# A graph-attention kernel: the verdict on its fast path is awaited inside one block, with TensorE's rarely used code laid out ahead of its last instructions

## What was changed

The second block is gone. The general path's code becomes five functions that the engines' parts of the first block call at their own ends. `if_general` begins with `eng.wait_ge(verdict, 14)`, so each engine waits for the verdict by itself and there is no barrier between the fast path and the load of `flag`; the barrier at the end of the one block that remains, and SP's wait for the stores ahead of it, stay. For ACT, DVE, POOL and SP the general code stands where it stood, behind the branch, which jumps over it. For TensorE the order in the program becomes: fast path, an unconditional jump to `pe_tail`, the general code (`pe_general`, which ends in a jump to `pe_end`), then `pe_tail` with the verdict's matmul, its wait, the load of `flag` and the branch back to `pe_general` or on to `pe_end`, which follows at once. The code of the general path itself is unaltered, and so are the fast path's instructions.

```diff
+        def if_general(eng):
+
+            eng.wait_ge(verdict, 14)
+            return eng.If(eng.value_load(flag[0:1, 0:1]) != 0)
+
+        def tensor_general(pe):
+            made = [0]
...
+        def sync_general(sp):
+            with if_general(sp):
+                for q in range(2):
+                    sp.wait_ge(stored[q], 16 * G)
...
+                sp.wait_ge(g_loaded, 64)
+            for q in range(2):
+                sp.wait_ge(stored[q], 16 * G)
...
                 for g in range(G - 2, G):
                     store(g, 0)
                     store(g, 1)
+                sync_general(sp)
...
                     finish(g, 0)
                     finish(g, 1)
+                gpsimd_general(pool)
...
                 ins.then_inc(out_scaled, 1)
+                scalar_general(act)
...
                 nc.vector.tensor_scalar(flag[:, :], ps_row[0:1, 0:1], total, None, ALU.not_equal).then_inc(verdict, 1)
-                dve.wait_ge(verdict, 14)
+                vector_general(dve)
...
                 last_sums()
+
+                before = nc.cur_bb
+                pe.br("pe_tail")
+                nc.switch_bb("pe_general", parent=before)
+                tensor_general(pe)
+                pe.br("pe_end")
+                nc.switch_bb("pe_tail", parent=before)
                 pe.wait_ge(verdict, 13)
                 nc.tensor.matmul(ps_row[0:1, 0:1], held[:, :], ones[:, 0:1], start=True,
                                  stop=True).then_inc(verdict_pe, 1)
-        with nc.Block() as block:
-            @block.tensor
-            def _(pe):
-                with if_general(pe):
-                    made = [0]
...
+                pe.wait_ge(verdict, 14)
+                pe.br_cond(pe.value_load(flag[0:1, 0:1]) != 0, "pe_general", "pe_end")
+                nc.switch_bb("pe_end", parent=before)
```

More of the change, by code:

```diff
@@ L246, in quad_tiles @@
             return slice(Q * i, Q * (i + 1))
+        QW = Q * P
+        xhat_t = a8[:, :, :, :].rearrange("p k r n -> p (k r n)").bitcast(F32)
+        wq, wk, w_t, q_cur = (x_tr[:, 0, n * P:(n + 1) * P] for n in range(4))
+        u2_rep = x_tr[:, 1, 0:P]
+        s_cur = sb("s_cur", [P, 1])
+        s_col = sb("s_col", [P, T])
+        neg_max = sb("neg_max", [P, 1])
+        row_sum = sb("row_sum", [P, 1])
+        a_row = a_sb[:, 0, :]
+        scores_row = a_sb[:, 1, :].bitcast(F32)
+        k_t = a_sb[:, 2, :].bitcast(F32)
@@ new lines, in graph_layers @@
+        q_t = a_sb[:, 3, :].bitcast(F32)
+        pairs_flat = e_sb[:, :, :].rearrange("p n c -> p (n c)")
+        p_t = pairs_flat[:, 0:N]
+        mask = pairs_flat[:, N:2 * N]
+        values = f_parts[:, :, :, :].rearrange("p a t d -> p (a t d)").bitcast(F32).rearrange("p (t d) -> p t d", d=D)
+        yg, yg2 = y[:, 0, :], y[:, 1, :]
+        g_loaded = sem("g_loaded")
+        g_made = sem("g_made")
+        g_kept = sem("g_kept")
+        g_small = sem("g_small")
+        g_adj = [sem(f"g_adj{n}") for n in range(2)]
@@ new lines, in graph_layers @@
+        g_query = [sem(f"g_query{n}") for n in range(2)]
+        g_prod = [sem(f"g_prod{n}") for n in range(2)]
+        g_vec = [sem(f"g_vec{n}") for n in range(2)]
+        g_exp = [sem(f"g_exp{n}") for n in range(2)]
+        g_pt = [sem(f"g_pt{n}") for n in range(2)]
+        g_pt_kept = [sem(f"g_pt_kept{n}") for n in range(2)]
+        g_sums = [sem(f"g_sums{n}") for n in range(2)]
+        g_rstd = [sem(f"g_rstd{n}") for n in range(2)]
+        g_stored = sem("g_stored")
+        KEPT = [4 * QUADS, 7 * QUADS]
@@ new lines, in scalar_general, with keep, keep_all, cols @@
+        def scalar_general(act):
+            with if_general(act):
+                kept = [0]
+                def keep(dst):
+                    kept[0] += 1
+                    act.wait_ge(g_made, kept[0])
+                    nc.scalar.copy(dst, bank[0][:, :]).then_inc(g_kept, 1)
+                def keep_all(dst):
+                    for i in range(QUADS):
+                        keep(dst(i))
+                def cols(buf):
+                    return lambda i: buf[:, i * QW:(i + 1) * QW]
+                def by_tile(buf):
+                    return lambda i: buf[:, Q * i:Q * (i + 1), :].rearrange("p q d -> p (q d)")
+                def tiles(n):
+                    with act.Fori(0, T) as t:
+                        act.dma_start(a_row, adj[bass.ds(t * P, P), :]).then_inc(g_adj[n], 16)
+                        act.wait_ge(g_vec[n], ROWS[n] * t + SCORED[n])
+                        nc.scalar.activation(scores_row, scores_row, ACT.Exp,
+                                             accum_out=row_sum[:, :]).then_inc(g_exp[n], 1)
+                        for c in range(QUADS):
+                            act.wait_ge(g_pt[n], QUADS * t + c + 1)
+                            nc.scalar.copy(p_t[:, c * QW:(c + 1) * QW], bank[c][:, :]).then_inc(g_pt_kept[n], 1)
+                        act.wait_ge(g_vec[n], ROWS[n] * (t + 1))
+                        if n == 1:
+                            act.dma_start(out_nat[:, bass.ds(t, 1), :], out_sb[:, 0:1, :]).then_inc(g_stored, 16)
+                            act.wait_ge(g_stored, 16 * (t + 1))
+                keep_all(cols(xhat_t))
+                keep_all(cols(q_t))
+                keep_all(cols(k_t))
+                keep_all(by_tile(values))
+                assert kept[0] == KEPT[0]
+                tiles(0)
+                keep_all(cols(xhat_t))
+                keep_all(cols(k_t))
+                keep_all(by_tile(values))
+                tiles(1)
@@ new lines, in sync_general @@
+        def sync_general(sp):
+            with if_general(sp):
+                for q in range(2):
+                    sp.wait_ge(stored[q], 16 * G)
+                sp.dma_start(wq, Wq).then_inc(g_loaded, 16)
+                sp.dma_start(wk, Wk).then_inc(g_loaded, 16)
+                sp.dma_start(x_sb[:, :, :], x_nat).then_inc(g_loaded, 16)
+                sp.dma_start(w_t, W.rearrange("o d -> d o"), allow_slow_non_contiguous=True).then_inc(g_loaded, 16)
+                sp.wait_ge(g_loaded, 64)
+            for q in range(2):
+                sp.wait_ge(stored[q], 16 * G)
@@ L942, in _ @@
                                  stop=True).then_inc(verdict_pe, 1)
[L945 to L975, removed]
```

324 lines of the change are left out of this document (134 added, 190 removed).

## The program it belongs to

```python
# layer 0: dot-product attention, with a mask
S = Q @ K.T                                   # Q = X@Wq, K = X@Wk, V = X@Wv
P = softmax(S + mask(A + I), axis=1);  x = layernorm(x + P @ V)
# layer 1: additive attention
h = x @ W.T + b_W
e = (h @ a1)[:, None] + (h @ a2)[None, :] + b_a[0];  e = where(e > 0, e, 0.2 * e)
scores = where(A > 0, e, -9e15)
x = layernorm(x + softmax(scores, axis=1) @ h)
```

## Baseline

| what | value |
|---|---|
| median of 3 runs | 266.54 us (266.38 to 266.73) |
| the profiled execution's own time | 265.94 us |
| span of the program's instructions in it | 264.1 us |
| PE busy (share of the span) | 234.8 us (89%) |
| DVE busy | 194.9 us (74%) |
| ACT busy | 149.3 us (57%) |
| POOL busy | 55.6 us (21%) |
| granted TensorE clock, mean | 0.974 |

### Profiler output for the unedited kernel

How to read it: one execution, slowest core, us unless ns; L and a number is a source line. 1 busy time by engine, 2 the same in 40 slices (tenths; PEclk the granted TensorE clock), 3 DMA queues, 4 the chain that set the end, 5 groups by cost and what they waited for, 6 DMA issues and landing times.

```text
span 264.1 us, 3966 instructions
## 1 busy us (share of the span) xinstructions
PE 234.8 (89%) x1493; PEld 131.5 (50%) x1493; DVE 194.9 (74%) x304; ACT 149.3 (57%) x182; POOL 55.6 (21%) x77
## 2 busy tenths in 40 slices
PE   2083998799999999999999999999999999999950
PEld 2082855445545544545555555555555555555520
DVE  1038394999999997797877777979777779798150
ACT  2055499878757997545089976450899762010031
POOL 2008233877662000000330000003300000033030
PEclk9999599999999999999999999999999999999995
DMA  5999989999999999999949999997399300010011
GB/s 157 316 396 387 354 196 394 387 385 386 386 389 384 387 384 387 386 385 387 348 105 282 398 396 387 387 386 293 87 288 386 122 0 0 2 40 11 32 40 45
DMA packets 40954, 71.74 MB, mean 272 GB/s; under 512 B 5859, under 2 KB 6116, under 8 KB 40932
## 3 DMA queue, kind: packets, MB, share of 16 engines
q1 hardware_dynamic: 40644, 71.33, 75.8%
q10 hardware_dynamic: 288, 0.13, 0.2%
HBM read 69.36 MB, written 2.10 MB: 271 GB/s over the span
## 4 chain that ended last, share of the span: by engine, by line
issue 42%; PE 22%; POOL 5%; ACT 1%; DVE 1%; POOLq 0%; ACTq 0%; DVEq 0%
PE banks L865 17%; PE banks L839 3%; POOL out_sb L367 2%; POOL frstd L360 2%; ACT a L425 1%; PE banks L880 1%; PE banks L794 1%; DVE e_sb L625 0%; ACT junk L440 0%; POOLq L248 0%; DVE bn L570 0%; ACT out_sb L494 0%; DVE c_word L610 0%; ACTq L248 0%; DVE frv L650 0%
## 5 line engine op out<-in xcount | busy, mean ns | idle before, releaser
L865 PE MATMUL banks<-e_sb,f_parts 128*128 128x512 f16 x768 | 183.6, 387 | 0.0
L625 DVE SCALAR_TENSOR_TENSOR e_sb<-R,c_word,banks 128x1024 f32<-128x1024 f32 x128 | 159.0, 1275 | 22.0 <-PE banks L839 18.9
L425 ACT ACTIVATE a<-a_sb 128x2048 fp8e4<-128x2048 int32 x64 | 119.5, 1904 | 25.5 <-PE banks L839 25.5
L865 PEld LDWEIGHTS banks<-e_sb,f_parts 128*128 128x128 f16 x768 | 71.0, 96 | 84.0 <-DVE e_sb L625 0.2
L360 POOL TENSOR_TENSOR frstd<-frv,minus_half 128x4 f32<-128x4 f32 x8 | 8.1, 1007 | 161.3 <-DVE frv L650 160.0
L839 PEld LDWEIGHTS banks<-ident,a 128*128 128x128 f16 x512 | 34.0, 99 | 15.7 <-issue 3.9
L839 PE MATMUL banks<-ident,a 128*128 128x128 f16 x512 | 39.4, 222 | 2.6 <-DVE e_sb L625 2.5
L440 ACT ACTIVATE junk<-y 128x128 f32<-128x128 f32 x28 | 8.3, 297 | 16.0 <-DVE y L641 16.0
L415 ACT ACTIVATE R<-banks 128x512 f32<-128x512 f32 x8 | 4.8, 595 | 21.0 <-PE banks L794 21.0
L392 ACT COPY x_tr<-banks 128x512 f32<-128x512 f32 x8 | 4.5, 578 | 15.7 <-PE banks L767 15.7
L327 POOL TENSOR_TENSOR rstd<-rv,minus_half 128x4 f32<-128x4 f32 x8 | 8.1, 1009 | 15.0 <-DVE rv L586 14.9
(11 more groups left out here) (103 smaller groups left out, 100.7 us busy)
## 6 DMA issues: line engine op xcount, KB each, us to landing
a_sb<-in_adj_dram SPq DMA_DIRECT2D x64, 1024.0 KB, 11.8
x_sb<-in_x_dram SPq DMA_DIRECT2D x8, 256.0 KB, 9.1
out_dram<-out_sb SPq DMA_DIRECT2D x8, 256.0 KB, 4.3
w_nat<-in_L_gnn_W_dram ACTq DMA_DIRECT2D x1, 64.0 KB, 2.4
wv<-in_L_gnn_Wv_dram ACTq DMA_DIRECT2D x1, 64.0 KB, 2.3
acol<-in_L_gnn_a_vec_dram SPq DMA_DIRECT2D x2, 0.5 KB, 2.1
bcol<-in_L_gnn_b_W_dram SPq DMA_DIRECT2D x1, 0.5 KB
brow<-in_L_gnn_b_W_dram SPq DMA_DIRECT2D x1, 0.5 KB
```

Of the source, the lines that this page charges most:

```text
L425: nc.scalar.activation(a8[:, n % 2, Q * h:Q * (h + 1), k * PW:(k + 1) * PW], a_parts[:, m % SLOTS, :, :], ACT.Relu, scale=ONE, saturate=Fa ...
L625: nc.vector.scalar_tensor_tensor(out=e_sb[:, k % NE, :], in0=R[:, g % 2, :], scalar=c_word[:, 2 * t + b:2 * t + b + 1], in1=ps_code[s % NA ...
L865: ins = nc.tensor.matmul(ps_acc[g % 2][h][:, :], f[:, j, :], e_half[:, k % NE, cols, part], start=(j == 0 and n == 0), stop=(j == T - 1 an ...
```

## Expected

TensorE's far verdict branch was taken to set the span's end. With it short, SP's drain at 261.06 plus 0.22 for the barrier gives 261.3 instead of 264.1; 2.8 off the median 266.54 gives 263.7 us, range 263.2 to 265.6.

## Timing with the edit

Change in run time: -1.0%.

The changed kernel takes 263.5 us (median of 10 runs, 262.91 to 265.56), the kernel before 266.53 (10 runs, 265.87 to 267.59). The ratio is 0.9897 with a 95% interval of 0.9872 to 0.9921, a gain of 2.75 us (2.1 to 3.4); the quotient of the two medians alone, 0.9886, lies inside the interval. 263.7 was predicted, a gain of 2.8.

The account below looks back on a forecast made before the run.

Parts of the forecast that it names:

- What bounded the kernel: At the span's end, TensorE's verdict branch of 3,334 ns, read as an instruction fetch, drains last; SP waits 3.0 us.
- Part 1: Between the blocks: without the barrier, `flag` loads start at 258.6 to 259.2; worth 1.0 us while TensorE's branch is last.
- Part 2: At TensorE's verdict branch: with its target right behind it, it takes 0.05 us instead of 3,334 ns.
- Part 3: Jump to `pe_tail`: 3.33 us from 254.5, mostly in TensorE's idle time; the verdict's matmul 0.4 to 0.5 late, costing nothing.
- no queue is passed ... nothing on the path moves data then: At the added jump: its queue 8 transfer, at about 255.5 to 256.5, falls between adjacency loads and last store, disturbing nothing.
- the cover of part 1: At the end: the last store's flight, 258.80 to 260.8, stays unchanged and keeps SP's drain at 261.06.
- B: At the verdict branch: one branch still fetches, 3.33 us; gain 1.0, median 265.5; chance 0.12 together with C's mild form.
- C: At the verdict's matmul: the jump ahead holds the verdict; mild median 265.8, slow 268.5; slow form's chance 0.04.
- D: At the last store: no change, as `flag` loads during its flight make it land 2.5 us later; chance 0.03.

Follow-up runs that it names:

- e1: Changed kernel with TensorE's general code behind its verdict branch, as in the kernel before; 265.4 us, ratio 0.9974 to the kernel before.
- e2: Changed kernel with a meeting of all five engines put back ahead of each load of `flag`; 263.08 us, ratio 0.9894 to the kernel before.
- e7: Changed kernel without the general path of ACT, DVE and POOL, with one more wait on POOL (its eight loads never ran); 263.71 us, 1 run.
- e9: Changed kernel with TensorE's general code at the start of its stream, jumped over there, no jump near the end; 265.15 us, ratio 0.9946.
- e10: Like e9, with the general code of ACT and DVE also at the start of their streams; 263.95 us, ratio 0.9910 to the kernel before.
- e8: Changed kernel without any general path, no load of `flag` or branch, SP waiting for both stores; 263.34 us, ratio 0.9888 to the kernel before.
- e4: Changed kernel without the general path, wait, load and branch of ACT, DVE and POOL; 264.03 us, ratio 0.9909 to the kernel before.
- e3: Changed kernel with TensorE's wait for `held` moved ahead of the jump to `pe_tail`; 264.73 us, ratio 0.9943 to the kernel before.
- e6: Changed kernel with ACT's and DVE's general code laid out like TensorE's, jumped over ahead of a tail; 263.86 us, ratio 0.9896.
- e5: Like e1, with a prefetch hint for the verdict branch's far target, given ahead of the wait for `held`; 266.04 us, ratio 0.9967.
- e11: Like e5, with the comparison turned round so that the far target is the taken one; 265.98 us, ratio 0.9977 to the kernel before.
- e12: Like e8, with eight loads of `flag` on POOL behind the verdict, each followed by a branch over a small memset; 266.35 us, 1 run.

## Looking back

### Why the prediction was right

The mechanism is the one that was forecast, and the end gained 2.55 us of the 2.83. That the medians' 263.5 meets 263.7 this closely is in part luck: the interval of the gain, 2.1 to 3.4, holds both figures, and the timing could not have shown the missing 0.28.

**What bounded the kernel: right.** TensorE's far branch was last; e1 kept it and lost 1.74 us against the changed kernel, e2 put a meeting in the barrier's place and lost nothing.

**Part 1, the barrier: right.** Worth 0.81 while the branch is last (1.0 was forecast; the fetch got longer by 0.46 among the store's packets, and TensorE's shorter load gave 0.25 back) and nothing beside the layout. The loads started at 259.38, in the earlier profile's time 258.60, as forecast. They took 0.26 less than the 0.76 that I carried over, which had no effect, as SP stood in its wait.

**Part 2, the short branch: right.** 93 ns against 50 forecast. The Trainium skill ("Runtime: NRT & Kernel Launch", "Instruction fetch mechanics") asks for a fetch only where the target is outside the pages at hand; the trace agrees, with 93 ns for the near target, 3,794 in e1 for the far one, and 3,552 for the added jump.

**Part 3, the jump: right in kind, two sizes off that partly cancel.** It began 0.28 us behind the start of the first of the last projections, not 0.7, and so 0.6 ahead of the start of the last one (255.49): the sequencer had handed on all eight by then. It took 3.55, not 3.33, a size for which the forecast had allowed up to 3.8. The matmul came 0.25 late (258.49 less the 0.78, against 257.45, is 257.71) where 0.45 was forecast, and `flag` was written at the same distance from the issue as before, 0.38 ahead of it.

**What failed: "no queue is passed ... nothing on the path moves data then", and with it the cover of part 1, the last store's flight, "which the change does not touch".** That step counted the jump's own transfer, at 255.8 to 257.1, and overlooked that the jump is followed by a second one, here 0.76 us after it ends (0.76 to 0.78 in eight traces more, 1.2 to 2.7 in e7, e9 and e10); in the kernel before such a one stood at 264.5, behind the span, where it could hurt nobody. In the changed kernel it runs from 0.39 ahead of the last store's issue to 0.81 behind it. The later it ends, the later the store lands:

| run | transfer of q8 ends | landing |
|---|---|---|
| e8, e9, e10 | none ends between issue and landing | 2.00 to 2.01 |
| e4 | 0.36 | 2.01 |
| e3 (the fetch itself) | 0.56 | 2.03 |
| e2 | 0.65 | 2.13 |
| changed kernel | 0.81 | 2.29 |
| e6 | 0.85 | 2.32 |
| e7 | 1.09 | 2.57 |

In the last five rows the landing is the transfer's end plus 1.48, to 0.01 us; in e4 that sum, 1.84, lies below the 2.0 that an undisturbed store takes. The reading is that both go through one of the 16 DMA engines and the store's share there waits; which engine carried a packet is not in the trace, so the shared engine is inferred from the times. The store's own packets bear it out. It has 128 of 2 KB and 16 closing ones of 4 bytes. In e8, e9, e10, e4 and e3 the last closing packet ends 1.66 to 1.67 us after the issue. In the changed kernel, e6 and e7 fifteen of them end by 1.67 and the sixteenth at 1.82, 1.85 and 2.10, behind data packets that follow each other at 80 ns: one sixteenth of the store comes late and the rest does not. In e2 all sixteen end by 1.66 and the landing, 0.47 behind the last as in those three, is 0.12 late all the same (0.34 to 0.36 behind it where nothing is late); that part is not explained by the packets.

That the transfer is the cause rests on the steady 1.48, on these packets and on e9, whose expectation named it beforehand. e1, e5 and e11 do not fit in the table: their fetch starts only at 1.8 to 2.0 and yet the store lands at 2.22 to 2.32, and one closing packet ends at 1.81 to 1.82, with no transfer of queue 8 that ends ahead of it. There the branch's request is open while the store's data move, and both come late; how, was not settled.

**The rivals.** B (one branch still fetches) did not happen by itself, and e1 shows its price: end 4.50, 1.74 more than the changed kernel, against 1.8 forecast. C's mechanism is real in e3: a jump that holds the verdict costs 1.05, far from the 2.5 at which the kernel would be slower. D, a later landing, happened in small: 0.28 of the 2.5 it needed, and by an instruction transfer, not by the loads: e7, with loads on TensorE and SP alone, landed latest.

No version is shown faster than the changed kernel by the timing. In the traces the floor, e8, ends 0.29 us earlier, and of the versions that keep the whole general path e2 ends 0.17 earlier, e9 and e10 0.28 to 0.29; the last two get x 1.05 and 1.42 us later.

### What to carry to other kernels

Look behind the last busy instruction: an engine's branch over code that never runs can set the end, and laying that code so that the engine jumps it in idle time, ahead of a short tail, takes it off the path; a barrier that stands beside a longer wait is worth nothing by itself. A fetch that is moved is still a DMA transfer, followed by another one: place both where no load or store on the path is issued or in flight. Here the second one went with a store that landed up to 0.57 us late, and the first one, at the kernel's start, with an issue on SP that took 1.0 to 1.6 us longer. For ends that differ by tenths, count from one fixed instruction of the trace, as the body varies by more from run to run.

### What the runs showed of the hardware

- TensorE's jump over some 1,150 instructions held its sequencer for 3.27 to 3.93 us in nine traces and for 3.79 to 4.06 in the three where it fell among the last store's packets (e1, e5, e11). From the branch to its packet it took 0.96 to 1.01 us in eight of the nine (1.38 in e6) and 1.46 to 1.64 in the three; the packet itself, 16 KB, took 0.96 to 1.48, and 1.34 to 1.49 passed from its end to the branch's. The other engines' branches and jumps over their own general code took 38 to 72 ns.
- A load of one word from SBUF into a register took 0.28 to 0.30 us in a row on POOL (e12), 0.47 to 0.55 behind a wait on five engines, and 0.56 instead of 0.29 (e12) and 0.73 to 0.85 instead of 0.47 to 0.55 (the kernel before, e2) while a 256 KB store read SBUF.
- A prefetch hint on TensorE's branch brought no transfer in either sense of the comparison (e5, e11).
- With a transfer of queue 8 beside it, SP's issue of a 256 KB load took 1.47 us (e9) and 1.99 (e10); in the twelve other traces it took 0.43.
